# Router products with the weights' two parts side by side

## The chip, the cores and the metric

The program runs on one core of one Trainium2 chip. The metric is the device time of one execution in microseconds (us); the median of several runs is compared.

## The reference, cut to what matters

Eight attention and feed-forward layers run first, then one mixture-of-experts block. The change lies in that block, where for each of 4096 rows of x (128 features) four logits are made:

```python
h_norm = layer_norm(h, rn_g, rn_b)
g = softmax(einsum('bsd,ed->bse', h_norm, router_w))   # 4 experts
top2_w, top2_idx = top_k(g, 2)
top2_w = top2_w / (sum(top2_w) + EPS_GATE)
hid = relu(layer_norm(einsum('bsd,edh->bseh', h, w1), ln_g, ln_b))
expert_out = einsum('bseh,ehd->bsed', hid, w2)
out = layer_norm(sum over the two best of expert_out * top2_w)
```

## The kernel before, in words

The eight layers fill the first 820 us or so and are not touched. The rows then pass through the block in 8 chunks of 512, each of 4 tiles of 128 rows. The work is written out engine by engine: every engine has its own list in program order, and semaphores hold an instruction until what it needs is there. `run_moe` calls each engine's `step(it, k, ...)`; in one step a chunk is routed (`routes`), the chunk before it is multiplied by its experts' weights and mixed (`mixes`), the one before that is normalised and stored (`ends`), and the next one is read in (`enters`). Chunk 0 is routed ahead of the steps, in `last_layer_norms`, where the last layer also ends.

Float32 operands are split into a high and a low part (`xe_h` and `xe_l`, `rw_h` and `rw_l`), and a product is the sum of three: high by high, low by high, high by low.

For the chunk being routed this is the order. On TensorE (PE), `gram(it, k, t)` (L940 to L954) makes a 128x512 product for each of the four tiles in PSUM bank `O[0]`, one after the other. On VectorE (DVE), `squares(it, k, t)` (L1342) reads it four times, and `gram` of the next tile waits for that. When the last tile's squares are done (`square_done`), `route(it, k)` (L930 to L939) starts on TensorE: for each tile three products with the tile of x as the stationary operand (128x128, loaded anew for each) and four columns of router weights as the moving one, twelve a chunk, all into `O[0]`. The last of them counts up `router_mm`.

On VectorE, `gates(it, k)` (L1364 on) waits for `router_mm` and `x_rstd_done`. It is a generator of 19 counted steps on small tiles (128x4 to 128x64), each of which waits for the one before (`previous()`): logits times 1/std (L1378, reads PSUM), plus the bias (L1382), the maximum (L1386) and its subtraction (L1389), the exponential on ScalarE (ACT, L581), the sum, the reciprocal and the product (L1393 to L1399), then the ranking and the gate weights. After the seventh `yield` come `split_std` (L1353 to L1359) and `low_x` (L1332); then the rest of the generator is woven in between with `mix_tile` (L1454, L1458) of the chunk before. `weave` takes one instruction of each generator in turn.

On TensorE, behind `route` in its list, come `turn_x` (four transposes, L904), `expert_out` of tile 0 of the chunk before (16 products, L963), `turn_std` (L886, waits for `split_std`), and `expert_out` of tiles 1 to 3. `mix_tile` on VectorE waits for `expert_out`. Behind `split_std` and `turn_std`, ScalarE copies the turned rows (L511), and the next step's `expert_hidden` (L922 to L926) needs them.

GpSimd (POOL) has powers of 128x4 tiles (L1764, L1769) and operations of 128x512 on SBUF (L1776, L1779, L1785).

Of the kernel before, what the change touches and what calls it, by code (L numbers as in the profile page):

```python
# [6 lines left out]
P = 128  # L7
CH = 512
TILES = CH // P
# [11 lines left out]
EXPERTS = 4  # L21
# [6 lines left out]
TE = TILES * EXPERTS  # L28
EPS_Z = 1e-6

ALU = mybir.AluOpType
ACT = mybir.ActivationFunctionType
F32 = mybir.dt.float32
F32R = mybir.dt.float32r
AX = mybir.AxisListType
# [3 lines left out]
def build(nc, x_in, w_in, par_in, const_in, w1_in, w2_in, moe_in, row_in, bias_in, out):  # L39
    with ExitStack() as ctx:  # L40
        def sb(name, shape, dt=F32):
            return ctx.enter_context(nc.sbuf_tensor(name, shape, dt))

        def sem(name):
            return ctx.enter_context(nc.semaphore(name))
# [67 lines left out]
        xe_h, xe_l = x1_h[:, 0:2 * CH], x1_l[:, 0:2 * CH]  # L113
# [8 lines left out]
        def small(n):  # L122

            at[0] += n
            return rz[:, at[0] - n:at[0]]
# [3 lines left out]
        std_parts = raw_part(6 * EW + 3 * P, TILES * SROWS)  # L129
        prep_small = sb("prep_small", [P, 3 * EXPERTS])  # L130
        rw, router_b, w1_mean = (prep_small[:, n * EXPERTS:(n + 1) * EXPERTS] for n in range(3))
        rw_h = sb("rw_h", [P, EXPERTS], F32R)
        rw_l = sb("rw_l", [P, EXPERTS], F32R)
        moe_eps = sb("moe_eps", [P, 1])
        stats = [small(6 * TILES) for _ in range(3)]
        mean = [small(TILES) for _ in range(3)]
# [10 lines left out]
        logits = small(TE)  # L147
# [17 lines left out]
        O = [ctx.enter_context(nc.psum_tensor(f"O{h}", [P, CH], F32)) for h in "ab"]  # L165
# [66 lines left out]
        rw_set = sem("rw_set")  # L232
# [29 lines left out]
        gate_step = sem("gate_step")  # L262
# [24 lines left out]
        def after(engine, semaphore, n):  # L287

            if n > 0:
                engine.wait_ge(semaphore, n)  # L290
# [36 lines left out]
                step(s, projected(s), s < UNITS, 0 < s <= UNITS, 2 <= s < UNITS + 2, s >= 3)  # L327

        MIXED = (O[1], L[1])
        GATE_STEPS = 19  # L330
        MOMENT_STEPS = 6

        def run_moe(step):
# [10 lines left out]
        def upto_chunk(it, k):  # L344
            return it * 2 + (k + 1)

        def tile(t, at=0):
            return slice(at + t * P, at + (t + 1) * P)

        def par_tile(k, t):  # L350
            return tile(t, k % 2 * CH)

        def par_tiles(k):
            return slice(k % 2 * TILES, (k % 2 + 1) * TILES)

        def by_tile(ap):
            return ap.rearrange("p (t e) -> p t e", t=TILES)

        def over_experts(ap):
            return ap.unsqueeze(2).to_broadcast([P, TILES, EXPERTS])  # L360
# [52 lines left out]
        def _(act):  # L413
# [152 lines left out]
            def roots_of_hidden(it, k):  # L566
# [7 lines left out]
                nc.scalar.activation(hid_std[:, 0:TE], hid_var[:, :], ACT.Exp, scale=0.5).then_inc(hid_std_done, 1)  # L574
                after(act, gate_step, (n - 1) * GATE_STEPS)
                nc.scalar.activation(hid_std[:, TE:2 * TE], hid_var[:, :], ACT.Exp, scale=-0.5).then_inc(hid_std_done, 1)

            def exp_logits(it, k):
                n = upto_chunk(it, k)
                act.wait_ge(gate_step, (n - 1) * GATE_STEPS + 4)  # L580
                nc.scalar.activation(exps[:, :], logits[:, :], ACT.Exp).then_inc(exps_done, 1)  # L581

            def step(s, p, attends, feeds, ends, closes):
# [122 lines left out]
        def _(pe):  # L706
# [222 lines left out]
            def route(it, k):  # L929

                n = upto_chunk(it, k)
                pe.wait_ge(xe_l_done, n)
                pe.wait_ge(square_done, n * TE)
                for t in range(TILES):
                    o = O[0][:, t * EXPERTS:(t + 1) * EXPERTS]
                    nc.tensor.matmul(o, xe_h[:, par_tile(k, t)], rw_h[:, :], start=True, stop=False)
                    nc.tensor.matmul(o, xe_l[:, par_tile(k, t)], rw_h[:, :], start=False, stop=False)
                    mm = nc.tensor.matmul(o, xe_h[:, par_tile(k, t)], rw_l[:, :], start=False, stop=True)
                mm.then_inc(router_mm, 1)  # L939

            def gram(it, k, t):
# [5 lines left out]
                elif t == 0:  # L947
                    after(pe, gate_step, (n - 2) * GATE_STEPS + 1)
                else:
# [150 lines left out]
        def _(dve):  # L1100
# [102 lines left out]
            def high_square(which, u, h):  # L1203
                assert which == h == 1
                dve.wait_ge(sq_done[1], upto(u, 1))
                after(dve, var_mm[1], upto(u - 1, 1))
                nc.vector.tensor_copy(sq_h[:, half(1)], y[1][:, half(1)]).then_inc(sqh_done[1], 1)
# [126 lines left out]
            def squares(it, k, t):  # L1334

                n = upto_chunk(it, k)
                dve.wait_ge(gram_mm, (n - 1) * TILES + t + 1)
                if t == 0:
                    after(dve, hid_std_done, 2 * (n - 1))
                for e in range(EXPERTS):  # L1340
                    i = t * EXPERTS + e
                    nc.vector.scalar_tensor_tensor(out=unused[:, tile(i % 8)], in0=O[0][:, tile(e)], scalar=1.0,  # L1342
                                                   in1=xt[:, par_tile(k, t)], op0=ALU.mult, op1=ALU.mult,
                                                   accum_out=hid_var[:, i:i + 1]).then_inc(square_done, 1)
                    yield
# [15 lines left out]
            def gates(it, k):  # L1361


                n = upto_chunk(it, k)  # L1364
                first = (n - 1) * GATE_STEPS
                done = [0]
# [4 lines left out]
                def count(instruction):  # L1371
                    instruction.then_inc(gate_step, 1)
                    done[0] += 1
# [1 line left out]
                four = [P, TILES, EXPERTS, EXPERTS]  # L1375
                dve.wait_ge(router_mm, n)
                dve.wait_ge(x_rstd_done, n)
                count(nc.vector.tensor_tensor(by_tile(logits[:, :]), by_tile(O[0][:, 0:TE]),  # L1378
                                              over_experts(x_rstd[:, par_tiles(k)]), ALU.mult))
                yield  # L1380
                previous()
# [28 lines left out]
                for out_, c in ((not_less, 0), (greater, TE)):  # L1410
# [30 lines left out]
                                              hid_std[:, TE:2 * TE], ALU.mult))  # L1441
                assert done[0] == GATE_STEPS

            def mix_tile(it, k, t):
# [3 lines left out]
                dve.wait_ge(expert_out_mm, (n - 1) * TILES + t + 1)  # L1448
                dve.wait_ge(gate_step, n * GATE_STEPS)
                for e in range(EXPERTS):  # L1450
# [25 lines left out]
            def weave(*sequences):  # L1476


                ended = object()
                left = list(sequences)  # L1480
                while left:
                    left = [sequence for sequence in left if next(sequence, ended) is not ended]
# [118 lines left out]
            def last_layer_norms():  # L1601
                u = UNITS - 1
                weave(squares(0, 0, 0))
                normalise(1, u - 1, 1)
                high(1, u - 1, 1)
                weave(squares(0, 0, 1))
                high_square(1, u, 1)
                low_square(1, u, 1)
                weave(squares(0, 0, 2))
                normalise(1, u, 0)  # L1610
                high(1, u, 0)
                weave(squares(0, 0, 3))
                normalise(1, u, 1)
                high(1, u, 1)
                gating = gates(0, 0)
                weave(itertools.islice(gating, 7))
                split_std(0, 0)
                weave(gating)

# [3 lines left out]
            def step(it, k, enters, routes, mixes, ends):  # L1623
                none = iter(())
                gating = gates(it, k) if routes else none
                if enters:
                    add_input(it, k + 1)
                weave(squares(it, k, 0) if routes else none, stats_mix(it, k - 2) if ends else none)
                weave(squares(it, k, 1) if routes else none, stats_z(it, k + 1) if enters else none)
                if ends:  # L1630
                    negate_mean(MIX, it, k - 2)
                weave(squares(it, k, 2) if routes else none, scale_x(it, k + 1) if enters else none)
                if routes:
                    weave(squares(it, k, 3))
                weave(itertools.islice(gating, 7))
                if routes:
                    split_std(it, k)
                if enters:
                    low_x(it, k + 1)
                weave(mix_tile(it, k - 1, 0) if mixes else none, itertools.islice(gating, 4))  # L1640
                summing = stats_sum(it, k - 2) if ends else none
                weave(mix_tile(it, k - 1, 1) if mixes else none, itertools.islice(gating, 3), summing)
                weave(mix_tile(it, k - 1, 2) if mixes else none, gating)
                weave(mix_tile(it, k - 1, 3) if mixes else none)
                if ends:
                    negate_mean(SUM, it, k - 2)
# [4 lines left out]
        def _(pool):  # L1651
# [46 lines left out]
                nc.gpsimd.tensor_copy(rn_b_all, moe_small[:, 1:2].to_broadcast([P, P])).then_inc(rn_b_set, 1)  # L1698

            def split_rw():  # L1700
                nc.gpsimd.tensor_copy(rw_h[:, :], rw).then_inc(rw_set, 1)
                pool.wait_ge(rw_set, 1)
                nc.gpsimd.tensor_tensor(rw_l[:, :], rw, rw_h[:, :].bitcast(F32), ALU.subtract).then_inc(rw_set, 1)

            def scale_w1(n):
                pool.wait_ge(w1c_set, 1 + n)
# [137 lines left out]
```

## Time and profile before

| | |
|---|---|
| median of 3 runs | 1033.63 us (1032.56 to 1033.70) |
| profiled execution, its own time | 1032.47 us |
| its span, first to last instruction | 1029.0 us |
| outside the span | 3.5 us |
| mean granted TensorE clock | 0.987 of full |
| the expert block in the span | from about 801 us to 1029 us |
| one chunk in the even run of steps | 22.88 us |

How to read it: the profile is one execution. A row of the timeline gives the start in us from the span's start, the duration in us, engine, source line and operation, the tile written and the tiles read, and in square brackets how long the engine had idled before and what released it. PE is TensorE's products, PEld its loads of the stationary operand. Products overlap, so the distance from one start to the next says what one costs in a row, not its duration. `Oa` is `O[0]`; small tiles of VectorE (logits, gates, statistics) are slices of one tensor `rz`, and `Kt` is where the squares go.

### The profile page before, as it was taken

To read this page: it belongs to the slowest core of one execution; us is meant where nothing else is said; L and a number is where in the kernel's file an instruction comes from. 1 tells how busy PE (TensorE), PEld (TensorE's weight loads), DVE (VectorE), ACT (ScalarE), POOL (GpSimd) and SP (SyncE) were. 2 spreads that over 40 slices of the span, in tenths; PEclk is the share of its full clock that TensorE was granted. 3 is DMA by queue.
4 is the path that set the end of the run, shared out by engine and by line. 5 is a ranking of instruction groups with operands and counts; after the bars stand their busy time and mean duration, and the time that the engine had idled before them with its cause. 6 is when DMAs were issued, how large, how long until landed. Compare 5 with 4: busy or idle time off the path is not lost. (4 is left out here: it accounts for less than half of the span.)

```text
span 1029.0 us, 13409 instructions
## 1 busy us (share of the span) xinstructions
PE 954.8 (93%) x3621; PEld 607.2 (59%) x3621; DVE 881.8 (86%) x2312; ACT 825.3 (80%) x1334; POOL 112.3 (11%) x113
## 2 busy tenths in 40 slices
PE   5899999999999999999999999999999779999993
PEld 3555555555555555555555555555555458777772
DVE  6768999999999999999999999999988667888864
ACT  4689999999999999999899999999988644444452
POOL 3100000000000000000000000000001202333332
PEclk9999999999999999999999999999999989999997
DMA  8000000000000000020000000000002000000000
GB/s 334 1 0 1 1 1 0 1 1 1 0 1 1 1 0 1 1 83 0 1 6 2 0 1 1 1 1 0 1 1 82 1 1 1 11 12 11 11 21 21
DMA packets 8184, 15.86 MB, mean 15 GB/s; under 512 B 944, under 2 KB 5424, under 8 KB 7984
## 3 DMA queue, kind: packets, MB, share of 16 engines
q1 hardware_dynamic: 7680, 14.82, 4.0%
q8 instruction: 31, 0.51, 0.2%
q14 instruction: 41, 0.34, 0.1%
q10 hardware_dynamic: 432, 0.20, 0.1%
HBM read 12.92 MB, written 2.10 MB: 15 GB/s over the span
## 5 line engine op out<-in xcount | busy, mean ns | idle before, releaser
L487 ACT ACTIVATE hid<-R,par 128x512 f32<-128x512 f32 x224 | 148.5, 698 | 14.2 <-PE R L713 12.2
L813 PE MATMUL Oa<-hid,wraw 128*128 128x512 f32 x256 | 133.6, 604 | 1.5
L813 PE MATMUL Ob<-hid,wraw 128*128 128x512 f32 x256 | 130.3, 592 | 0.0
L711 PE MATMUL R<-x_h,wf_h 128*128 128x512 f32 x224 | 105.6, 471 | 0.5 <-ACT hid L487 0.5
L711 PE MATMUL R<-xr_h,wqkv_h 128*128 128x512 f32 x160 | 87.5, 547 | 14.1 <-DVE cen L1586 10.2
L468 ACT ACTIVATE rs<-SV,eps_ln 128x512 f32<-128x512 f32 x128 | 88.3, 690 | 7.2 <-PE SV L851 5.1
L1189 DVE SCALAR_TENSOR_TENSOR y<-x,par,y 128x512 f32<-128x512 f32 x120 | 87.4, 747 | 4.3 <-ACT y L496 4.0
L1200 DVE TENSOR_TENSOR y_l<-y,y_h 128x512 fp32r<-128x512 f32 x128 | 87.7, 685 | 1.2
L712 PE MATMUL R<-x_l,wf_h 128*128 128x512 f32 x224 | 87.9, 393 | 0.0
L713 PE MATMUL R<-x_h,wf_l 128*128 128x512 f32 x224 | 87.9, 393 | 0.0
L473 ACT ACTIVATE rs<-rs 128x512 f32<-128x512 f32 x128 | 80.7, 631 | 1.2
L851 PE MATMUL SV<-y,mean_all 128*128 128x512 f32 x128 | 66.1, 598 | 2.5 <-ACT y L457 1.8
L1176 DVE SCALAR_TENSOR_TENSOR V<-Q,kv,rz 128x512 f32<-128x512 f32 x64 | 46.6, 748 | 24.1 <-ACT rz L452 24.1
L813 PEld LDWEIGHTS Oa<-hid,wraw 128*128 128x128 f32 x256 | 45.9, 188 | 35.3 <-ACT hid L487 25.9
L711 PEld LDWEIGHTS R<-x_h,wf_h 128*128 128x128 f32 x224 | 42.0, 187 | 41.5 <-issue 35.6
L712 PE MATMUL R<-xr_l,wqkv_h 128*128 128x512 f32 x160 | 63.8, 398 | 0.0
L713 PE MATMUL R<-xr_h,wqkv_l 128*128 128x512 f32 x160 | 63.7, 398 | 0.0
L813 PEld LDWEIGHTS Ob<-hid,wraw 128*128 128x128 f32 x256 | 48.3, 189 | 26.2 <-issue 18.2
L1196 DVE CAST y_h<-y 128x512 fp32r<-128x512 f32 x128 | 55.5, 434 | 9.0 <-PE R L830 6.8
L711 PEld LDWEIGHTS R<-xr_h,wqkv_h 128*128 128x128 f32 x160 | 30.6, 191 | 54.1 <-DVE xr_l L1245 27.9
L562 ACT ACTIVATE reluq<-V,rz 128x128 f32<-128x128 f32 x32 | 13.2, 482 | 60.4 <-DVE rz L1473 44.6
L457 ACT ACTIVATE y<-Ca 128x512 f32<-128x512 f32 x64 | 38.0, 594 | 27.2 <-PE Ca L830 27.2
(216 smaller groups left out, 2434.8 us busy)
## 6 DMA issues: line engine op xcount, KB each, us to landing
wraw<-w_dram SPq DMA_DIRECT2D x7, 768.0 KB, 12.1
x<-x_dram SPq DMA_DIRECT2D x8, 256.0 KB, 5.9
Q<-x_dram SPq DMA_DIRECT2D x1, 2048.0 KB, 7.7
out_dram<-reluq SPq DMA_DIRECT2D x8, 256.0 KB, 2.3
wraw<-w_dram SPq DMA_DIRECT2D x2, 512.0 KB, 5.4
wraw<-w_dram SPq DMA_DIRECT2D x1, 576.0 KB, 6.4
wraw<-row_dram SPq DMA_DIRECT2D x1, 512.0 KB, 5.2
wraw<-bias_dram SPq DMA_DIRECT2D x1, 512.0 KB, 6.4
```

The source lines that it names most:

```text
L468: nc.scalar.activation(rs[:, half(h)], SV[:, :], ACT.Ln, bias=eps_ln[:, :]).then_inc(ln_done[which], 1)
L473: nc.scalar.activation(rs[:, half(h)], rs[:, half(h)], ACT.Exp, scale=-0.5).then_inc(rs_done[which], 1)
L487: nc.scalar.activation(hid[:, m * CH:(m + 1) * CH], HIDDEN[m][:, :], GELU, bias=param(u // 4, BF1 + m % FB)).then_inc(hid_done, 1)
L711: nc.tensor.matmul(bank, w_h, a_h, start=True, stop=False)
L712: nc.tensor.matmul(bank, w_h, a_l, start=False, stop=False)
L713: return nc.tensor.matmul(bank, w_l, a_h, start=False, stop=True)
L813: mm = nc.tensor.matmul(O[h][:, :], raw(u // 4, WF2 + j * P, P), hid[:, m * CH:(m + 1) * CH], start=(j == 0), stop=(j == FB - 1))
L851: mm = nc.tensor.matmul(SV[:, :], mean_all[:, :], y[which][:, half(h)], start=True, stop=True)
L1176: nc.vector.scalar_tensor_tensor(out=V[:, half(h)], in0=Q[:, chunk(u, h)], scalar=kv[:, b:b + 1], in1=rz[:, half(h)], op0=ALU.mult, op1=AL ...
L1189: nc.vector.scalar_tensor_tensor(out=g, in0=t, scalar=b, in1=g, op0=ALU.add, op1=ALU.add).then_inc(y_done[which], 1)
L1196: nc.vector.tensor_copy(y_h[:, half(h)], y[which][:, half(h)]).then_inc(yh_done[which], 1)
L1200: nc.vector.tensor_tensor(y_l[:, half(h)], y[which][:, half(h)], y_h[:, half(h)].bitcast(F32), ALU.subtract).then_inc(yl_done[which], 1)
```

## The change

The router weights' two parts lie side by side in one tensor of eight columns. For each tile, x high is multiplied by all eight at once (high and low weights, the two results in separate columns of `O[0]`), then x low by the four high columns is added to the first four. That is eight products a chunk. A reduction on VectorE then adds the two halves while it reads PSUM, and the product with 1/std, which read PSUM before, reads and writes the logits in SBUF. The gating has 20 counted steps instead of 19, so the constants that count them, the wait of the exponential and the two `islice` counts go up by one. The two GpSimd instructions that split the weights write to slices.

```diff
+        rw_parts = sb("rw_parts", [P, 2 * EXPERTS], F32R)
+        rw_h, rw_l = rw_parts[:, 0:EXPERTS], rw_parts[:, EXPERTS:2 * EXPERTS]
...
-        GATE_STEPS = 19
+        GATE_STEPS = 20
...
-                act.wait_ge(gate_step, (n - 1) * GATE_STEPS + 4)
+                act.wait_ge(gate_step, (n - 1) * GATE_STEPS + 5)
...
                 for t in range(TILES):
-                    o = O[0][:, t * EXPERTS:(t + 1) * EXPERTS]
-                    nc.tensor.matmul(o, xe_h[:, par_tile(k, t)], rw_h[:, :], start=True, stop=False)
-                    nc.tensor.matmul(o, xe_l[:, par_tile(k, t)], rw_h[:, :], start=False, stop=False)
-                    mm = nc.tensor.matmul(o, xe_h[:, par_tile(k, t)], rw_l[:, :], start=False, stop=True)
+                    both = O[0][:, 2 * t * EXPERTS:2 * (t + 1) * EXPERTS]
+                    nc.tensor.matmul(both, xe_h[:, par_tile(k, t)], rw_parts[:, :], start=True, stop=False)
+                    mm = nc.tensor.matmul(both[:, 0:EXPERTS], xe_l[:, par_tile(k, t)], rw_h, start=False, stop=True)
                 mm.then_inc(router_mm, 1)
...
-                count(nc.vector.tensor_tensor(by_tile(logits[:, :]), by_tile(O[0][:, 0:TE]),
+                parts = O[0][:, 0:2 * TE].rearrange("p (t j e) -> p t e j", t=TILES, j=2)
+                count(nc.vector.tensor_reduce(by_tile(logits[:, :]), parts, AX.X, ALU.add))
+                yield
+                previous()
+                count(nc.vector.tensor_tensor(by_tile(logits[:, :]), by_tile(logits[:, :]),
                                               over_experts(x_rstd[:, par_tiles(k)]), ALU.mult))
...
-                weave(itertools.islice(gating, 7))
+                weave(itertools.islice(gating, 8))
```

## Rows read from the trace of the kernel before

**Rows 1.** The page's part 1: busy us (share of the span) and instructions.

```profile
PE 954.8 (93%) x3621; PEld 607.2 (59%) x3621; DVE 881.8 (86%) x2312; ACT 825.3 (80%) x1334; POOL 112.3 (11%) x113
```

**Rows 2.** Waits, 830 to 1029 us: total us, times, longest us.

```profile
DVE rz L1378 <- PE Oa L938: 12.9, 8, 1.7
DVE Kt L1342 <- PE Oa L953: 10.9, 9, 2.1
```

**Rows 3.** Timeline of VectorE, start of chunk 2's gating.

```profile
870.90 0.08 DVE L1342 DVE_READ_ACCUMULATOR Kt<-Oa,x 128x1 f32 x1
872.63 0.17 DVE L1378 TENSOR_TENSOR rz<-Oa,rz 128x16 f32<-128x16 f32 x1 [1.66 <-PE Oa L938]
872.84 0.17 DVE L1382 TENSOR_TENSOR rz<-rz,prep_small 128x16 f32<-128x16 f32 x1
873.05 0.17 DVE L1386 TENSOR_REDUCE rz<-rz 128x4 f32<-128x16 f32 x1
873.26 0.18 DVE L1389 TENSOR_TENSOR rz<-rz 128x16 f32<-128x16 f32 x1
```

**Rows 4.** Timeline of TensorE: chunk 2's router products, first and last; chunk 3's last gram.

```profile
871.13 0.24 PE L936 MATMUL Oa<-rw_h,x_h 128*128 128x4 f32 x1 [0.19 <-DVE Kt L1342]
...
872.35 0.25 PE L938 MATMUL Oa<-rw_l,x_h 128*128 128x4 f32 x1
...
891.95 0.47 PE L951 MATMUL Oa<-xr_h,x_h 128*128 128x512 f32 x1 [1.15 <-DVE Kt L1342]
```

**Rows 5.** Timeline of VectorE in chunk 0: a wider reduction and its successor.

```profile
836.26 0.22 DVE L1418 TENSOR_REDUCE rz<-rz 128x16 f32<-128x64 f32 x1
836.51 0.17 DVE L1422 SCALAR_TENSOR_TENSOR rz<-rz 128x16 f32<-128x16 f32 x1
```

**Rows 6.** Timeline, what follows the gating in chunk 2, then in chunk 7.

```profile
874.52 0.17 DVE L1359 TENSOR_TENSOR wraw<-rz,std_h 128x16 f32<-128x16 f32 x1
874.74 0.61 PE L886 MATMUL SV<-consts,wraw 128*36 128x128 f32 x4
...
987.51 0.61 PE L886 MATMUL SV<-consts,wraw 128*36 128x128 f32 x4 [0.25 <-DVE wraw L1359]
```

**Rows 7.** Timeline of chunk 0's routing and what follows it.

```profile
830.89 0.24 PE L936 MATMUL Oa<-rw_h,x_h 128*128 128x4 f32 x1 [1.11 <-DVE Kt L1342]
...
831.79 0.35 PE L936 MATMUL Oa<-rw_h,x_h 128*128 128x4 f32 x1
...
832.86 0.35 PE L938 MATMUL Oa<-rw_l,x_h 128*128 128x4 f32 x1
833.25 0.17 DVE L1378 TENSOR_TENSOR rz<-Oa,rz 128x16 f32<-128x16 f32 x1 [1.32 <-PE Oa L938]
...
835.35 1.04 PE L886 MATMUL SV<-consts,wraw 128*36 128x128 f32 x4 [2.14 <-DVE wraw L1359]
...
838.91 0.29 DVE L1342 SCALAR_TENSOR_TENSOR Kt<-Oa,x 128x128 f32<-128x128 f32 x1 [0.56 <-PE Oa L953]
```

**Rows 8.** Windows: stretch, busy us by engine, granted clock (PEclk), DMA share, GB/s.

```profile
837.00:838.00 1.00, 1.00 (x4) 0.73 (x3) 0.90 (x5) 0.02 (x1) 0.00 (x0) 0.50 0.00 0
838.00:839.00 1.00, 1.00 (x6) 0.81 (x5) 0.44 (x2) 0.60 (x1) 0.00 (x0) 0.94 0.00 0
884.00:895.00 11.00, 9.65 (x46) 7.19 (x47) 7.61 (x59) 8.73 (x22) 6.51 (x6) 1.00 0.09 25
```

**Rows 9.** Timeline of GpSimd and VectorE where both read SBUF.

```profile
871.16 1.26 POOL L1779 TENSOR_TENSOR V<-V,expk 128x512 f32<-128x512 f32 x1
...
887.54 1.28 POOL L1785 TENSOR_TENSOR expk<-x,wraw 128x512 f32<-128x512 f32 x1
...
888.16 0.69 DVE L1280 TENSOR_TENSOR rz<-rz 128x4 f32<-128x4 f32 x1
```

**Rows 10.** Groups by line: count, then busy us, mean ns of one, idle before.

```profile
L1342 DVE SCALAR_TENSOR_TENSOR Kt<-Oa,x 128x128 f32<-128x128 f32 x128 | 32.9, 281 | 10.9 <-PE Oa L953 10.9
...
L1378 DVE TENSOR_TENSOR rz<-Oa,rz 128x16 f32<-128x16 f32 x8 | 1.4, 175 | 12.9 <-PE Oa L938 12.9
```

More of the change, by code:

```diff
@@ L131, in build @@
         rw, router_b, w1_mean = (prep_small[:, n * EXPERTS:(n + 1) * EXPERTS] for n in range(3))
-        rw_h = sb("rw_h", [P, EXPERTS], F32R)
-        rw_l = sb("rw_l", [P, EXPERTS], F32R)
+        rw_parts = sb("rw_parts", [P, 2 * EXPERTS], F32R)
+        rw_h, rw_l = rw_parts[:, 0:EXPERTS], rw_parts[:, EXPERTS:2 * EXPERTS]
         moe_eps = sb("moe_eps", [P, 1])
@@ L1634, in step @@
                     weave(squares(it, k, 3))
-                weave(itertools.islice(gating, 7))
+                weave(itertools.islice(gating, 8))
                 if routes:
@@ L1700, in split_rw @@
             def split_rw():
-                nc.gpsimd.tensor_copy(rw_h[:, :], rw).then_inc(rw_set, 1)
+                nc.gpsimd.tensor_copy(rw_h, rw).then_inc(rw_set, 1)
                 pool.wait_ge(rw_set, 1)
-                nc.gpsimd.tensor_tensor(rw_l[:, :], rw, rw_h[:, :].bitcast(F32), ALU.subtract).then_inc(rw_set, 1)
+                nc.gpsimd.tensor_tensor(rw_l, rw, rw_h.bitcast(F32), ALU.subtract).then_inc(rw_set, 1)
             def scale_w1(n):
```

## The prediction, made before the change was run

> **What bounds the kernel now.** I read the page first. TensorE is busy 93% of the span and VectorE 86% [rows 1], which are averages over two different programs, so they say nothing of the router, whose products exist only after 830 us. I therefore read the waits of that part. The first operation of the gating (L1378) waits for the last router product 8 times, 12.9 us in all, and the squares (L1342) wait for the gram products 10.9 us in all [rows 2]. Those are the places where TensorE holds VectorE up; the rest of a chunk's round is VectorE's own list, or something VectorE has just released.
>
> The timeline of one chunk shows the first of them link by link. The squares of the last tile end at 870.98; the first router product starts at 871.13, released by them; the twelfth starts at 872.35 and ends at 872.60; the gating starts at 872.63, after 1.66 us of idle VectorE [rows 3, 4]. So squares, twelve products and gating stand in one line with nothing beside them, eight times in the program. I read the exact length of the twelve from starts: 1.22 us over 11 distances, 0.111 us each. A product's own duration (0.25) is overlapped and is not its cost.
>
> **What goes.** Four of the twelve products: 4 x 0.111 = 0.44 us a chunk. The wider products (8 columns instead of 4) I charge nothing: the distance is 0.111 with four columns, and each product loads a 128-column stationary tile, which stays. Four of the eight products keep four columns anyway. The end of a chain of products and the handing over to VectorE (0.03 us after its end) remain.
>
> **What comes.** One operation on VectorE in a list where each waits for the last: what counts is start to start. From PSUM, L1378 to its successor: 0.21; between SBUF operations of 16 elements, 0.21; the reduction from 16 to 4, 0.21 [rows 3]. The reduction from 64 elements to 16 takes 0.25 [rows 5]. The new one reads 32 and writes 16, so I interpolate between 16 and 64 elements read: 0.21 + 16/48 x 0.04 = 0.22, and take 0.225. No row shows a reduction that reads PSUM, nor a read of it with a stride of four. Lower bound 0.20 (a row's 0.21 with the rounding of starts); upper bound 0.32, from the squares, which read 128 elements of PSUM in 0.281 [rows 10], plus the 0.04 that a hand-over adds in rows 3. The value lies by the 16- and 64-element rows, which are nearest. The product with 1/std was 0.175 from PSUM [rows 10] and its SBUF neighbours have 0.17: moving it from PSUM to SBUF changes nothing by those rows.
>
> The Trainium skill, "VectorE: DVE Perf Modes", in the section on the TRN2 errata, gives a fixed 58 cycles for an operation from SBUF and 120 from PSUM at 0.96 GHz. By it the new reduction would be 0.16 us and the product would fall from 0.14 to 0.08, a net charge of 0.10 instead of 0.225. The trace does not agree: 0.17 for both sources.
>
> **How it runs on in a chunk of the even part.** Everything that gating releases starts 0.44 - 0.225 = 0.22 us earlier, if nothing else was about to be late. The critical neighbour is TensorE's `turn_std`: it starts at 874.74, and `split_std` on VectorE ends at 874.69 [rows 6], while `expert_out` of tile 0 keeps TensorE busy right up to it: a tie. With the change TensorE is free 0.44 earlier and `split_std` is done 0.22 earlier, so `turn_std` starts 0.22 earlier and TensorE idles 0.22 before it, for nothing. Chunk 7 already shows that wait: 0.25 us for L1359 [rows 6]. Behind it `expert_out` of tiles 1 to 3, `mix_tile` and the next `expert_hidden` all move by the same 0.22. The other waits of the next step are released by VectorE's own list, so they move along. That is why I let the full 0.22 through in each of seven chunks: 7 x 0.22 = 1.53.
>
> **Chunk 0** is different. Its products start at full clock, but soon after 831 the granted clock is one half, 1.2 GHz of 2.4: five distances from 831.79 to 832.86 make 0.214 each [rows 7]. Four fewer save 0.86 there, less 0.225: gating ends 0.63 earlier. Then TensorE works through `turn_std` and `expert_hidden` at the half clock from 835.35 on until the clock returns just after 838.0 [rows 7, 8], and the squares of chunk 1 wait for it (838.91, 0.56 us). If the clock returns at the same moment, what was moved forward is half-speed work, and 0.63 us of it is worth 0.32 at full clock. I take 0.32. Lower bound: in an execution whose half-clock stretch lies elsewhere the saving is 0.22, or 0.12 with the dear reduction; upper bound 0.65, if the clock's return moves along.
>
> **The rest** costs nothing on the chain. The split of the weights is two GpSimd instructions of unchanged size, done while the layers still run. Counts and `islice` keep the weaving as it was, each wait standing on the same operation. No DMA is added or moved. The wait added in front of the product with 1/std stands before the remaining gating, `split_std`, `low_x` and `mix_tile`; its price is in the 0.225.
>
> **Sum.** 1.53 + 0.32 = 1.85 us earlier. Bounds: 7 x 0.12 + 0.12 = 1.0 and 7 x 0.24 + 0.65 = 2.3. The profiled execution took 1032.47 (span 1029.0 and 3.5 around it), so it would take 1030.6. Its time is 1.16 below the median of the runs shown, whose own spread is 1.14; a new median is to be set beside a median: 1033.63 - 1.85 = **1031.8**. The bound of 0.2% is 2.07 us, so "faster" means below 1031.56, and the forecast lies 0.2 us on the "same" side of it.
>
> **Rivals.**
>
> *The new operation is nearly free.* If reduction and product together cost only 0.10 more (a short PSUM read, and a cheaper product from SBUF), each chunk gains 0.34: 7 x 0.34 + 0.42 = 2.8, 1030.8. Against it: VectorE's small operations from 4 to 16 elements, from either memory, take 0.17 or 0.18 in the rows. For it: no such reduction is in the trace.
>
> *The product with 1/std meets GpSimd.* It used to read PSUM and one SBUF tile; now it reads two in SBUF. L1280, with two SBUF inputs, takes 0.69 instead of 0.17 beside GpSimd's L1785, and ends when that does (888.85 and 888.82) [rows 9]. GpSimd's L1779 ends at 872.42 [rows 9]; the product would start at 872.63 - 0.44 + 0.22 = 872.41. So near a tie costs 0.01 us. But if the hold outlasts the end in the trace, it can cost up to what keeps L1382 untouched today, 0.2 us, in the five chunks where L1779 lies there: a gain of 1.85 - 1.0 = 0.9, 1032.8. The Trainium skill, "SBUF — State Buffer", in its section "Who interferes with whom", says that a VectorE instruction with two SBUF inputs and a GpSimd instruction that reads SBUF exclude each other for a whole instruction, while a reduction never contends; L1280's row agrees.
>
> *The clock falls in the even part: slower.* Chunk 0's router lost the full clock after TensorE had idled 1.11 us [rows 7] and shorter spells before; in the even chunks TensorE idles 1.15 us before the last gram [rows 4] and stays at full clock [rows 8]. The change adds 0.22 us of idleness before `turn_std` and takes out activity near it. If the clock fell to half there, TensorE's part of the chain would double: at most the 1.2 us that the squares wait (10.9 over 9, [rows 2]) and the 1.2 of the shortened router wait, 2.4 a chunk. One such chunk turns the gain into a loss of 0.5, still within 0.2%; from two on the kernel is slower, by 3.0, and all six alike give 1033.63 - 1.85 + 14.4 = 1046. Against it: the even chunks fall at varied phases already and none has dropped, and a shorter router also brings the dense `expert_out` nearer.
>
> **How the numbers follow.** Forecast 0.70: with the runs' scatter of about 0.6 around 1031.8, and the threshold at 1031.56, I give 0.26 of it to faster and 0.44 to same. Nearly free operation 0.12, all faster. GpSimd 0.12, all same. Clock 0.06, slower. Together faster 0.38, same 0.56, slower 0.06. Range 1030.3 to 1033.2: the bounds of the sum (1031.3 to 1032.6) widened by the runs' scatter and reaching over both small rivals.
>
> **What would show it.** In the changed kernel: 32 products and 32 loads fewer in the whole program (8 x 4), VectorE's wait for the router 1.22 instead of 1.66, the reduction 0.17 to 0.19 long and 0.22 ahead of the product, an idle spell of about 0.2 before L886's counterpart, a chunk's period 22.66 instead of 22.88, and half clock nowhere between 840 and 1010. A period unchanged, or a product of 0.3 us and more beside L1779, would make the forecast wrong.

## The result, and the profile after

The changed kernel takes 1029.35 us (median of 6 runs, 1027.49 to 1030.36), the kernel before 1033.18 beside it (6 runs): ratio 0.9963, 95% interval 0.9951 to 0.9975. A second measurement, experiment 5, gave 1029.39 (12 runs) against 1032.45 (26 runs): 0.9976 (0.9967 to 0.9985). So the kernel is faster by 2.5 to 3.8 us, where 1.85 was forecast, and its time lies 2.45 below the 1031.8 forecast and 0.95 below the range. The 3.8 is the high end: the six runs of before have a median 0.7 above the 1032.5 of the 72 later ones. By the prediction's bound of 1031.56 this is "faster", to which it gave 0.38.

The page's part 1 after: 32 matmuls and 32 loads fewer, as forecast, and VectorE 8 instructions more [rows 1].

```profile
PE 952.5 (93%) x3589; PEld 602.8 (59%) x3589; DVE 882.4 (86%) x2320; ACT 825.3 (80%) x1334; POOL 112.2 (11%) x113
```

Waits of 830 to 1029 us, after. Each row gives total us, times and longest us. VectorE waits for the router 7 times instead of 8, 1.21 each instead of 1.66 [rows 2]. The weight load of `turn_std` (PEld) now waits for `split_std` in every chunk, 2.5 us in chunk 0 and some 0.3 in each of the others.

```profile
DVE Kt L1342 <- PE Oa L953: 12.1, 9, 2.8
...
DVE rz L1379 <- PE Oa L938: 8.5, 7, 1.2
...
PEld SV L887 <- DVE wraw L1359: 4.7, 8, 2.5
```

VectorE's timeline after, start of chunk 2's gating, then of chunks 3 and 4. This answers to [rows 3]: the reduction (L1379) starts 0.23 ahead of the product with 1/std (L1382), and the product still takes 0.17 although it now reads SBUF.

```profile
872.70 0.19 DVE L1379 TENSOR_REDUCE rz<-Oa 128x16 f32<-128x32 f32 x1 [1.21 <-PE Oa L938]
872.93 0.17 DVE L1382 TENSOR_TENSOR rz<-rz 128x16 f32<-128x16 f32 x1
873.14 0.18 DVE L1386 TENSOR_TENSOR rz<-rz,prep_small 128x16 f32<-128x16 f32 x1
...
895.39 0.19 DVE L1379 TENSOR_REDUCE rz<-Oa 128x16 f32<-128x32 f32 x1 [1.21 <-PE Oa L938]
...
918.06 0.19 DVE L1379 TENSOR_REDUCE rz<-Oa 128x16 f32<-128x32 f32 x1 [1.21 <-PE Oa L938]
```

From 872.70 to 895.39 is 22.69 and on to 918.06 is 22.67; the same two distances of the kernel before start at 872.63 [rows 3] and end in these rows:

```profile
895.51 0.17 DVE L1378 TENSOR_TENSOR rz<-Oa,rz 128x16 f32<-128x16 f32 x1 [1.66 <-PE Oa L938]
...
918.41 0.17 DVE L1378 TENSOR_TENSOR rz<-Oa,rz 128x16 f32<-128x16 f32 x1 [1.66 <-PE Oa L938]
```

that is 22.88 and 22.90. The even part gives what the sum said, 0.21 to 0.23 a chunk. TensorE's timeline of chunk 2, after: the wider product has the same distance of 0.11 [rows 4].

```profile
871.64 0.24 PE L937 MATMUL Oa<-rw_parts,x_h 128*128 128x8 f32 x1 [0.20 <-DVE Kt L1342]
871.74 0.25 PE L938 MATMUL Oa<-rw_parts,x_l 128*128 128x4 f32 x1
...
872.41 0.25 PE L938 MATMUL Oa<-rw_parts,x_l 128*128 128x4 f32 x1
```

Chunk 0, after (TensorE, then VectorE). All eight products ran before the granted clock fell, at about 833.5; before, the clock fell in the middle of the twelve [rows 7].

```profile
831.43 0.24 PE L937 MATMUL Oa<-rw_parts,x_h 128*128 128x8 f32 x1 [1.12 <-DVE Kt L1342]
...
832.20 0.25 PE L938 MATMUL Oa<-rw_parts,x_l 128*128 128x4 f32 x1
834.82 1.04 PE L887 MATMUL SV<-consts,wraw 128*36 128x128 f32 x4 [2.37 <-DVE wraw L1359]
```

```profile
832.49 0.19 DVE L1379 TENSOR_REDUCE rz<-Oa 128x16 f32<-128x32 f32 x1
832.72 0.17 DVE L1382 TENSOR_TENSOR rz<-rz 128x16 f32<-128x16 f32 x1
```

Windows, after (stretch, busy us by engine, granted clock, DMA share, GB/s): one half in 834 to 840, full in 841 to 1010. The first row is a shorter stretch at one half, 3.4 us long, that ends before chunk 0's router starts.

```profile
820.00:823.00 3.00, 3.00 (x9) 2.18 (x9) 2.76 (x8) 1.88 (x2) 0.52 (x1) 0.50 0.00 0
...
834.00:840.00 6.00, 5.18 (x15) 4.02 (x16) 4.37 (x26) 1.19 (x2) 0.00 (x0) 0.50 0.00 0
...
841.00:1010.00 169.00, 156.63 (x966) 130.25 (x965) 128.74 (x767) 75.17 (x180) 52.10 (x47) 1.00 0.04 11
```

The kernel before has such a stretch as well, at another place of the last layer:

```profile
824.50:827.50 3.00, 2.74 (x6) 1.29 (x4) 1.60 (x10) 1.48 (x3) 0.00 (x0) 0.50 0.00 0
```

The profiled execution took 1029.55 (span 1027.8 and 1.75 around it) against 1032.47 (1029.0 and 3.5). Its span is only 1.2 shorter, because the layers ahead of the router ended later this time. Two turns on TensorE mark the same two points in both kernels, one ahead of chunk 0's routing and one in the first step behind it. After, then before:

```profile
801.48 0.60 PE L898 MATMUL Cb<-consts,y 128*128 128x128 f32 x4
...
840.35 0.61 PE L898 MATMUL Cb<-consts,y 128*128 128x128 f32 x4
```

```profile
800.74 0.60 PE L897 MATMUL Cb<-consts,y 128*128 128x128 f32 x4
...
839.64 0.60 PE L897 MATMUL Cb<-consts,y 128*128 128x128 f32 x4
```

From the first point to the end it is 226.3 after and 228.3 before: 1.9 less. All of it lies behind the second point (187.45 against 189.36). Between the two points, where chunk 0 is routed, the lengths are 38.87 and 38.90: chunk 0 gave nothing in this pair. Its router did end earlier, and its `turn_std` started 33.34 behind the first point instead of 34.61. But the clock, which fell later, also came back later, 38.9 behind the first point instead of 37.4, so the work behind the router ran longer at half speed.

### The profile page after: what moved, and what is told of

It is laid out like the page before. It is cut to its first block and busy times, and to the rows that moved or that the text cites. A ratio compares the mean times of both kernels' runs of the same rounds, so it can differ in the third digit from the quotient of the medians.

```text
span 1027.8 us, 13353 instructions
## 1 busy us (share of the span) xinstructions
PE 952.5 (93%) x3589; PEld 602.8 (59%) x3589; DVE 882.4 (86%) x2320; ACT 825.3 (80%) x1334; POOL 112.2 (11%) x113
```

## The experiments

"Period" is the distance between the first gating operations of two chunks in the even part. "Outside" is a run's time less its span. Twelve experiments on two chips, each beside the kernel before on its own chip, which had medians of 1032.48 (29 runs), 1032.45 (26) and 1032.48 (17).

### 1. The kernel before against itself

No edit. 

> The kernel before, unchanged, timed against itself. The change moved the median by 3.83 us, but the span of the profiled execution by only 1.2 (1029.0 to 1027.8): 3.47 us lay around the span before and 1.79 after it. Theory A (those 1.7 us are a property of the built program): here again 3.4 to 3.5 us around the span in every run, span about 1029.5, ratio 1.000 within 0.001. Theory B (they are of the session or of the profile): the time around the span varies from run to run, between 1.8 and 3.5.

Measured: 1032.13 (11 runs), ratio 0.9996 (0.9986 to 1.0006). The spans of the 29 runs of before beside it reach from 1028.5 to 1032.5, a scatter of 4 us of an unchanged program. Outside the span lay 1.8 to 2.5 us in all 40 runs, not 3.4 (theory B). In its profile the half clock lasts longer than in the first profile of before:

```profile
832.00:842.00 10.00, 7.77 (x26) 6.57 (x27) 6.33 (x33) 2.01 (x6) 0.00 (x0) 0.50 0.00 0
```

The kernel's own middle is 1032.5, so the 1033.63 from which the forecast was subtracted, a median of three runs, was 1.15 too high.

### 2. Eight products, no reduction

The changed kernel without its reduction. It leaves out x's high part by the weights' low part: the gating reads only the four left columns of each tile.

```
-                count(nc.vector.tensor_reduce(by_tile(logits[:, :]), parts, AX.X, ALU.add))
...
+                count(nc.vector.tensor_tensor(by_tile(logits[:, :]), parts[:, :, :, 0],
```

> Eight products a chunk as in the changed kernel, without the added reduction: the product with 1/std reads the first halves from PSUM, so the part of x high by low weights is left out of the logits. 19 counted steps. Isolates the four products taken out. Mechanism of the prediction: 0.444 us a chunk off, period in the even part 22.44 against 22.88, wait for the router 1.21; span shorter by 3.1 to 3.8. If the 1.7 us around the span go with TensorE's shorter program (theory A1), 1.8 around the span here; if they go with VectorE's longer one (A2), 3.5.

Measured: 1026.51 (6 runs), ratio 0.9948 (0.9931 to 0.9965). Gating of chunks 3 and 4 on VectorE:

```profile
892.76 0.17 DVE L1379 TENSOR_TENSOR rz<-Oa,rz 128x16 f32<-128x16 f32 x1 [1.21 <-PE Oa L938]
...
915.21 0.17 DVE L1379 TENSOR_TENSOR rz<-Oa,rz 128x16 f32<-128x16 f32 x1 [1.21 <-PE Oa L938]
```

Period 22.45: four products are worth 0.44, and all of it comes through. The reduction costs the 0.22 between this and the changed kernel's 22.67. The mean span is 4.9 shorter (1025.5 against 1030.4), where 3.1 to 3.8 were expected. In its profile the surplus is the clock's: the second stretch at half clock is 3.4 us long instead of 6.8, and the two turns lie 37.26 apart instead of 38.90, 1.2 more than four products explain. With six runs whose spans reach over 4.1 us it isn't sure that the shorter router brings this about.

### 3. Twelve products and the reduction

The changed kernel, with its wider product taken apart again:

```
+                    nc.tensor.matmul(both[:, 0:EXPERTS], xe_h[:, par_tile(k, t)], rw_h, start=True, stop=False)
+                    nc.tensor.matmul(both[:, 0:EXPERTS], xe_l[:, par_tile(k, t)], rw_h, start=False, stop=True)
+                    mm = nc.tensor.matmul(both[:, EXPERTS:2 * EXPERTS], xe_h[:, par_tile(k, t)], rw_l, start=True, stop=True)
```

> Twelve products a chunk as before, the product of x high and low weights into its own four columns, and the added reduction of the changed kernel; the same logits. 20 counted steps. Isolates the added operation: 0.22 to 0.23 us a chunk more, period 23.10, span longer by 1.6 to 1.8. Around the span: A1 (TensorE's program length) 3.5, A2 (VectorE's program length) 1.8.

Measured: 1034.16 (11 runs), ratio 1.0011 (1.0 to 1.0021), mean span 1.6 longer. Gating of chunks 3 and 4:

```profile
898.56 0.19 DVE L1380 TENSOR_REDUCE rz<-Oa 128x16 f32<-128x32 f32 x1 [1.66 <-PE Oa L939]
...
921.67 0.19 DVE L1380 TENSOR_REDUCE rz<-Oa 128x16 f32<-128x32 f32 x1 [1.66 <-PE Oa L939]
```

Period 23.11, 0.22 above before. The two halves of the change add up: -0.44 and +0.22. But over the part from chunk 1's gating to the end this kernel lost only 1.13 (178.50 to 179.63), not 7 x 0.22 = 1.54. That pointed to something that the reduction takes away, which experiments 8 and 12 look for.

### 4. The layout alone

Before, with both parts of the weights as halves of one tensor. 

> The kernel before with the router weights' two parts in one tensor instead of two, and nothing else: the same instructions on every engine. If the time around the span goes with the memory layout (theory A3), 1.8 around the span here; if with the length of a program, 3.5. The span is that of before by every theory: period 22.88, ratio 1.000 within 0.001 unless A3, then 0.998.

Measured: 1032.68 (12 runs), ratio 1.0000 (0.9991 to 1.001); period 22.89, outside 2.05. No effect of the layout shows, in the span or outside it.

### 5. The changed kernel again

No edit. 

> The changed kernel once more, on the chip and beside the runs that the next three share. Sum now held: 8 x (0.444 - 0.223) = 1.77, plus 0.47 from VectorE's list (theory S, below), plus about 1 us from the half-clock stretches around chunk 0 (theory K): mean span 3.0 to 3.3 below that of before. Rival R (the first result was helped by its session, 3.5 us around the span of the old profile): 1.8 to 2.3 below.

Measured: 1029.39 (12 runs), spans 1027.86 in the mean against 1030.23 of before: 2.4 in the span, and 0.25 outside it (1.8 against 2.05 in the median). The expectation for the span, 3.0 to 3.3, missed; 2.4 is nearer to rival R (1.8 to 2.3), and the difference of the two means is sure only to some 0.7. The medians outside were 1.79 to 1.84 for every kernel with eight or four products a chunk and 1.89 to 2.08 for every one with twelve. The number of products isn't all of it, since experiment 3 has 1.96 and experiment 6, with 21 products more than before, 1.89. The 3.5 of the first profiled execution was not usual: the 72 runs of before beside these kernels had 1.8 to 3.3.

### 6 and 7. The clock held, before and after

TensorE gets 21 products of 512 columns, whose result nobody reads, in the thin stretch around chunk 0, six ahead of `turn_x` of chunk 1 and 3, 1, 2, 3 and 6 at five places of `last_layer_norms` on TensorE.

```
+            def hold(n):
+                for _ in range(n):
+                    nc.tensor.matmul(R[0][:, :], cen[:, :], gram_h, start=True, stop=True)
```

> The kernel before with 21 further 512-column products into a bank that is free (R[0]), put where TensorE idles between 815 and 836 us, results unused: 6 ahead of turn_x(0, 1), 3, 1, 2 and 3 ahead of the gram products and the route of chunk 0, 6 ahead of its turn_std. Theory K (stretches at half clock around chunk 0 lengthen the chain by 1 to 3 us, differently from run to run, and more so with twelve products): full clock from 820 us on in the profile, span 2 us or more shorter than before's, spread of the spans under 1.5 us. Rival: the half-clock stretches cost nothing on the chain or stay; span as before or longer by the products' own time.

> The changed kernel with the same 21 further products. With the clock held in both, the difference to the run before it should be the sum without the clock. Theory K and S: 1.77 + 0.47 = 2.2 us (between 2.0 and 2.5). If the difference is 3 or more, the surplus over my sum is not the clock's. If it is 1.8, theory S is wrong about the whole.

Measured: before, held, 1028.85 (8 runs), ratio 0.9972 (0.9962 to 0.9982); after, held, 1027.47 (5 runs), ratio 0.9953 (0.9939 to 0.9967). Windows of the held kernel before: full clock where it was one half.

```profile
832.00:840.00 8.00, 7.37 (x36) 5.53 (x37) 5.30 (x32) 2.61 (x5) 0.00 (x0) 1.00 0.00 0
```

The mean span falls by 3.1 in before (1030.2 to 1027.1) and by 2.4 in after (1027.9 to 1025.4), and the spans of one kernel reach over 1.1 and 1.0 us where they reached over 4.6 and 2.6. By these means the half clock costs before 0.7 more than it costs after, but the standard error of that is 0.4, so it isn't shown to be more than nothing. The mean granted clock over the runs speaks against a difference: 0.987 in the 26 runs of before and 0.987 in the 12 of the changed kernel beside them. With the clock held the change is worth 1.7 in the mean span, below the 2.0 to 2.5 expected (sure to some 0.5), and 2.16 by the two profiles, each from its first turn of y to the end. That leaves theory S, the stall that experiments 8 and 12 look into, open here. Between the two turns of y the held kernels take 36.33 and 36.13: chunk 0 gives 0.20, as any other chunk. Against these the half clock, less the filler's own time, cost 2.6 us in the first profile of before and 2.7 in that of the changed kernel.

### 8. Six small sets at the start of VectorE's list

Before, with six sets of a 128x1 tile at the start, each waiting for the last. 

> The kernel before with six memsets of one column, each waiting for the one before it, at the very start of VectorE's list, where it idles for its first load. Theory S: in the builds with VectorE's old list a stall of 0.35 us with nothing to wait for stands at one and the same instruction (L1454 in the step after chunk 5's gating, 949.24 in the profile), and 0.1 more a step later; with the changed kernel's further instructions both are gone. It hangs on the place in VectorE's program, not on the router: here the stall is gone from that step, period 22.88 to 22.9 throughout, span shorter by 0.3 to 0.5. Rival: the stall is tied to what the step does, and stays: 23.23.

Measured: 1032.47 (12 runs), ratio 1.0002 (0.9992 to 1.0013). What it is about is a pair of rows of the kernel before, in the step behind chunk 5's gating (VectorE's timeline):

```profile
948.81 0.17 DVE L1294 TENSOR_SCALAR rz<-rz 128x4 f32<-128x4 f32 x1
949.24 0.35 DVE L1454 TENSOR_SCALAR V<-Ob,rz 128x128 f32<-128x128 f32 x1 [0.26 <-issue]
```

From start to start 0.43, with nothing to wait for that the profile shows. The same pair in the changed kernel:

```profile
948.49 0.17 DVE L1294 TENSOR_SCALAR rz<-rz 128x4 f32<-128x4 f32 x1
948.57 0.35 DVE L1458 TENSOR_SCALAR V<-Ob,rz 128x128 f32<-128x128 f32 x1
```

0.08. With a smaller one of 0.1 a step later, the stall makes the period from chunk 5 to 6 23.24 in before and 22.67 after: 0.35 more than the other periods give. The kernel before and the six kernels without a reduction or an added set (experiments 2, 4, 6, 9, 10, 11) stall at this place; none of the three with the reduction does (the changed kernel, experiments 3 and 7). In experiment 8 the long period is gone (22.88), but the stall is there one step later, on the same line of the source, where the period is 21.14 instead of 20.89. So neither side of the expectation held as written: the stall moved and did not go, and the time is unchanged.

```profile
973.64 0.35 DVE L1461 TENSOR_SCALAR V<-Ob,rz 128x128 f32<-128x128 f32 x1 [0.26 <-issue]
```

### 9. Eight products in plain float32

```
+                    nc.tensor.matmul(o, xe_h[:, par_tile(k, t)].bitcast(F32), rw, start=True, stop=False)
+                    mm = nc.tensor.matmul(o, xe_l[:, par_tile(k, t)].bitcast(F32), rw, start=False, stop=True)
```

> Eight products a chunk in plain float32: x's high and x's low part, each by the router's unsplit float32 weights, added up in one region of the accumulator, so that VectorE's first gating operation reads finished logits as before and there is no reduction. It computes what the kernel before computes and a little more (low by low). Theory C (a float32 product of 8 columns takes the place of one in the rounded type at the same price of 0.111 us): the period from gating to gating is 22.44 us as in the eight products without reduction (before 22.88), the span 1024.5 to 1027.5, the time 3.5 to 6 us under before. Rival D (a float32 product is run as several passes, each with its load): with four passes 32 x 0.111 against 12 x 0.111, so 2.2 us more a chunk than before, period 25.1, time 15 to 18 us above before; with two passes 16 against 12, period 23.3, time 3 us above before.

Measured: 1039.2 (6 runs), ratio 1.0063 (1.0048 to 1.0079). Theory C fell. TensorE's timeline shows each product as two records (x2), 0.22 from product to product:

```profile
923.81 0.36 PE L936 MATMUL Oa<-prep_small,x_h 128*128 128x4 f32 x2 [0.21 <-DVE Kt L1341]
924.02 0.36 PE L937 MATMUL Oa<-prep_small,x_l 128*128 128x4 f32 x2
924.25 0.36 PE L936 MATMUL Oa<-prep_small,x_h 128*128 128x4 f32 x2
```

So 16 passes against 12: 22.88 + 4 x 0.111 = 23.3, rival D with two passes. The Trainium skill, "FP8 and Floating Point Precision", section "TensorE Precision Notes", says that true FP32 takes four passes through the array; an estimate from that puts the period at 25.1. The trace shows two records a product, and the undisturbed period fits two. VectorE's gating of chunks 2, 3 and 4:

```profile
877.50 0.18 DVE L1377 TENSOR_TENSOR rz<-Oa,rz 128x16 f32<-128x16 f32 x1 [2.10 <-PE Oa L937]
...
900.84 0.17 DVE L1377 TENSOR_TENSOR rz<-Oa,rz 128x16 f32<-128x16 f32 x1 [2.10 <-PE Oa L937]
...
925.76 0.18 DVE L1377 TENSOR_TENSOR rz<-Oa,rz 128x16 f32<-128x16 f32 x1 [2.10 <-PE Oa L937]
```

The first distance is 23.34, the second 24.92. The windows tell why:

```profile
901.00:904.00 3.00, 3.00 (x16) 3.00 (x15) 2.00 (x11) 0.70 (x2) 0.00 (x0) 0.50 0.00 0
904.00:925.00 21.00, 19.25 (x116) 15.76 (x115) 16.13 (x100) 9.99 (x24) 7.74 (x7) 0.99 0.05 14
```

TensorE's clock fell to one half right behind the router's 1.8 us of narrow passes, in the even part. That happened three times in this profile (from 901.0, 972.7 and 996.5 on), and each stretch of 3.4 us cost some 1.2 to 1.6. It is the loss that the slower rival of the prediction feared, in a kernel that does the opposite of the change: it adds passes, where the rival had added idleness.

### 10. Four products in plain float32

ScalarE also copies the turned x in full; the weights are not split.

```
+                nc.scalar.activation(xe_f[:, :], C[:, :], ACT.Copy).then_inc(xe_f_done, 1)
...
+                    mm = nc.tensor.matmul(o, xe_f[:, tile(t)], rw, start=True, stop=True)
```

> ScalarE also copies the turned x in full float32 into a buffer of 512 columns (one more copy of about 0.5 us a chunk, before that of the high part), and the router takes four float32 products a chunk by the unsplit weights: no reduction, no split of the weights. Theory C with the copy hidden under TensorE's gram products: another 4 x 0.111 = 0.44 us off each chunk against the eight float32 products, period 22.0, time 6 to 9 us under before. C with the copy on the path (the high part and what waits for it come 0.5 us later in every chunk): period 22.5 or above, time 3 us under before or less. Rival D, four passes: 16 x 0.111, period 23.3, about 3 us above before; two passes: 8 x 0.111, period 22.4, 3 to 5 us under before.

Measured: 1027.82 (5 runs), ratio 0.9956 (0.9944 to 0.9968). Gating of chunks 3 and 4:

```profile
894.42 0.18 DVE L1388 TENSOR_TENSOR rz<-Oa,rz 128x16 f32<-128x16 f32 x1 [1.17 <-PE Oa L948]
...
916.83 0.17 DVE L1388 TENSOR_TENSOR rz<-Oa,rz 128x16 f32<-128x16 f32 x1 [1.17 <-PE Oa L948]
```

Period 22.41: eight passes, as in experiment 2, and no reduction. ScalarE's copy is off the path. This beats the changed kernel by 1.6 in the medians.

### 11. The same, with the clock held

> The four float32 products a chunk, and the 21 filler products of 512 columns around chunk 0 that kept TensorE's granted clock full in the two held kernels. The clock theory expects a further 2.5 to 3 us under the four float32 products alone (before lost 3.1 with them, after 2.4), no half clock between the start of the filler and the end, and spans within 1 us of each other. Rival: the filler stands in front of the copy's readers and takes as much as it gives, under 1 us.

Measured: 1025.6 (5 runs), ratio 0.9932 (0.9919 to 0.9944), spans 1023.2 to 1024.7. Full clock from 801 to 850 us in its profile. Its 2.4 in the mean span under experiment 10 is just short of the 2.5 expected and far from the rival's 1; the spans reach over 1.5 us, where 1 was expected. It is the fastest kernel that computes everything: 3.8 below the changed one.

### 12. One small set in each chunk's gating

```
+                after(dve, pad_set, n - 1)
+                nc.vector.memset(pad[:, 0:1], 0.0).then_inc(pad_set, 1)
```

> Before, with one more set of a 128x1 tile on VectorE behind the first gating operation of each chunk, eight in all, nothing waits for them. The theory that VectorE's stall of 0.35 us (in the step behind chunk 5's gating) stands where a count of its instructions puts it: the stall leaves that step or moves, the long period becomes 22.9, and the others grow by at most 0.06 us each (the set's own time in the chain to TensorE), time within 0.6 us of before. Rival: the stall is bound to that work and not to the list, and the long period stays 23.2 to 23.3, the time 0.2 to 0.6 us above before.

Measured: 1032.05 (11 runs), ratio 0.9999 (0.999 to 1.0007); periods 22.89, 22.90, 22.90 and, from chunk 5 to 6, 22.89. The pair of rows in this kernel:

```profile
950.00 0.17 DVE L1296 TENSOR_SCALAR rz<-rz 128x4 f32<-128x4 f32 x1
950.08 0.35 DVE L1458 TENSOR_SCALAR V<-Ob,rz 128x128 f32<-128x128 f32 x1
```

0.08: the stall is gone, with an instruction that does nothing for anybody. So it hangs on what else stands in VectorE's list, not on the router or the reduction. In 800 to 1030 us no other took its place. The time of the whole scatters too much to show it, but from chunk 1's gating to the end this profile has 178.07 where before has 178.50.

## Why the prediction was wrong

**What held.** Four products off: 0.44 a chunk, forecast 0.44 (experiment 2). The reduction: 0.192 long and 0.22 to 0.23 from start to start, forecast 0.225 (experiment 3). Both together 0.22 in each even chunk. Wider products cost nothing. VectorE's wait for the router is 1.21, forecast 1.22. The clock stays full from 841 to 1010. `split_std` is what `turn_std` waits for; only the form was off, since the idle time forecast for the products stands at their weight loads (4.7 us over 8 in the waits, 2.5 of it in chunk 0). In chunk 2 the product starts 0.05 later than `split_std` ends.

**The rivals.** *Nearly free operation:* no. The Trainium skill's errata figures ("VectorE: DVE Perf Modes") gave a net charge of 0.10; the runs show 0.22, and the product takes 0.17 from either memory. *GpSimd:* the near tie came as I had put it (the whole part stands 0.5 later in this profile):

```profile
871.67 1.26 POOL L1783 TENSOR_TENSOR V<-V,expk 128x512 f32<-128x512 f32 x1
```

It ends at 872.93, when the product starts. In experiment 3 GpSimd's operation ends 0.44 before the product and the step is still 0.22, so the tie holds nothing up. *Clock in the even part:* not here; experiment 9 shows that the clock can fall there, when narrow passes are added, and that its price, 1.2 to 1.6 a stretch, is below the 2.4 that I had put.

**What failed: three steps.**

First, the baseline, and it is nearly half of the miss. I subtracted from 1033.63, the median of three runs, although the profiled execution stood at 1032.47 and I noted it. Against the kernel's middle of 1032.5 the same sum gives 1030.65, and 1.3 of the 2.45 us are left. My reason, a median beside a median, weighed a median of three as if it were sure; its scatter is that of single runs, which reach from 1030.0 to 1034.8.

Second, the sum, "1.53 + 0.32 = 1.85 us earlier". By medians the gain is 3.1, by experiment 5's ratio 2.5. The router's part is 8 x 0.22 = 1.76 by the periods of experiments 2 and 3. Two terms were missing, and one stays unsure:

- 0.45 for the stall behind chunk 5's gating and its small follower. I had said that the other waits move along with VectorE's own list, without having looked at "issue" in the waits: it shows in the trace of before. That it would go couldn't be derived from there. Experiment 12 takes it away by itself: 0.35 at the long period, 0.10 a step later.
- 0.25 outside the span, by the medians of experiment 5. I had given nothing for it.
- 0.2 to 0.7 for the half clock around chunk 0, of which the forecast had 0.10 (0.32 less the even chunk's 0.22). The larger value is the difference of the two held means (3.1 less 2.4), the smaller what the span's 2.4 leaves once the 2.16 of the held profiles is taken off; zero lies within the error. Without this term the sum is 2.5, with it 2.7 to 3.2. That the shorter router makes long stretches rarer isn't shown.

Third, the mechanism behind chunk 0's 0.32, "if the clock returns at the same moment". It did not: in the profiled pair it came back some 1.5 us later, counted from the turn of y, and what the router gained there was lost again, 0.03 instead of 0.32, below the lower bound of 0.12. I had priced one execution's stretch as if it stood still. It moves and changes its length from run to run (6.8 us in both first profiles, 10.2 in experiment 1, 3.4 in experiment 2), and a second one of 3.4 us, in the last layer (824.5 to 827.5 in the trace of before), I had overlooked. The held kernels show what is left of chunk 0 without the clock: 0.20. In this pair the step made the forecast too large; over all runs the clock's share is the unsure term above.

The bounds covered only the router's arithmetic, at most 2.3. The baseline's own uncertainty, more than 1 us either way with three runs, stood in the range as scatter around a middle taken for known.

**What stays open.** By what rule VectorE's stall comes to its place: six instructions ahead of it moved it by a step in experiment 8; in experiment 12 six stand ahead of the old place and seven ahead of the new one, and it is at neither. One set position in the list doesn't fit experiment 8 by itself: with more instructions ahead of it, it would fall on an earlier one, and the stall came later. Why 0.25 go outside the span isn't known either. Nor is the clock's share settled: by these means it lies anywhere from nothing to some 1.5 us.

## What to carry to other kernels

Where a chain is serial, start-to-start distances of one chunk, times the chunks, gave the change to 0.02 us each; what is not in the arithmetic is the rest of the time. Before subtracting from a median of three runs, set it beside the profiled execution and let the range take in the baseline's error. And look in the trace of before for idle time with no releaser and for half-clock stretches: an edit of a few hundred nanoseconds can shift either, and here filling the thin stretch around chunk 0 with products that nobody needs took 3.1 us off the kernel before, as much as the change did.

## What the runs showed of the hardware

- A stream of router products, each with its own 128-column load, has a distance of 0.111 us with four or eight columns. A plain float32 product takes two such passes, 0.22.
- Around chunk 0 TensorE's granted clock is one half for 3.4 to 10.2 us, amid idle spells of 1.1 and 2.1 to 2.4 us, and in nine of the eleven profiles without filler for 3.4 us more in the last layer. 21 products of 512 columns there keep it at full speed. They take 3.1 us off the mean span of the kernel before, and the spans reach over 1.1 us (8 runs) instead of 4.6 (26 runs).
- In the first pair of profiles the shorter router didn't bring the full clock back sooner: the stretch at half clock began and ended 1.5 us later, counted from the turn of y, and took back the gain of chunk 0 (38.87 against 38.90 us between the two turns).
- In the even part of these profiles the clock stayed full with 12 narrow passes in a row (1.3 us) and fell three times with 16 (1.8 us, one profile).
- VectorE can stall 0.35 us with nothing to wait for (0.43 from start to start instead of 0.08), at a place that other instructions in its list move or remove.
